# RWKV stage of a vision tower: two thirds of the mixes between the residual tiles, all squares on ScalarE, the short tile's products in column halves

## The chip, the cores and the metric

The kernel runs on 1 core of one Trainium2 chip. The metric is device time in microseconds of one execution, start to end; lower is better.

## What is computed

The whole program is a small vision tower: patches to 2304 tokens of 256 channels (64 images of 36 tokens), four RWKV layers, one attention block and eight experts. The change lies in the RWKV layers alone. One of them, cut to what matters:

```python
h = layernorm(x, ln1_w[l], ln1_b[l]); hh = time_shift(h)
xk = h * tmk[l] + hh * (1 - tmk[l])          # mixes of stream 0, 1, 2
xv = h * tmv[l] + hh * (1 - tmv[l])
xr = h * tmr[l] + hh * (1 - tmr[l])
k, v, sr = xk @ Wk.T, xv @ Wv.T, sigmoid(xr @ Wr.T)
x = x + (sr * wkv(time_decay[l], time_first[l], k, v)) @ Wo.T
h = layernorm(x, ln2_w[l], ln2_b[l]); hh = time_shift(h)
xk = h * cmk[l] + hh * (1 - cmk[l]); xr = h * cmr[l] + hh * (1 - cmr[l])
kf = square(relu(xk @ Wck.T))                # 1024 wide
x = x + sigmoid(xr @ Wcr.T) * (kf @ Wcv.T)
```

`wkv` is a running recurrence over the 36 tokens of an image, done with scans on VectorE.

## The kernel before

The 2304 tokens are cut into 4 chunks of 576 (16 images). A step is one chunk in one layer, so RWKV has 16 steps. Within a chunk, work by tokens goes over five tiles, four of 128 rows and a short one of 64 (`TILES`). Work by channels has 128 channels on the partitions, two blocks `b` of them, and 576 tokens in a row. Each engine has its own program, written out by hand in `step(s)`; semaphores (`Made`) join them. There is no scheduler: the order in the code is the order on the engine.

For step s (the next chunk's first half is done ahead, one step early):

- TensorE: `output(s)` multiplies `ys` by `Wo`, tile by tile, into the two banks of `ps_tok` (L743); then the key, value and receptance products of step s+1 (`keys`, L709), the transposes (L680), `channel_keys(s)` (f16 products into `ps_mat`, L761), `channel_gate(s)` (L772) and `channel_values(s)` (L782), eight accumulated products per tile.
- VectorE: `residual1(s)` adds the output product's tiles to X (L1029); statistics and normalising for step s and s+2 (L983, L997); `mix_b(s)` (L1035, L1043, L1080); then `scan(s+1)` (L1090 to L1129), which makes `ys` of step s+1. In the middle of the scan, `mix_a(s+2)` makes the difference `dh` (L1035, L1038) and all six mixes `xa` (three streams, two blocks; L1043).
- ScalarE: evictions of the keys and transposes, `channel_keys(s)`: eight blocks m of ReLU out of PSUM (L891), with the square of the even ones (L897) and, after m = 1 and m = 3, the exponentials of the scan (L880, L882); then the evictions of gate and values (L903, L909).
- GpSimd: the square of the four odd blocks (`squares`, L624), the roots for the norms, the low parts of the f16 weights (L632), and `residual2(s)` (L642, L650, L652), which adds the gated values to X.

`output(s+1)` waits for `ys_made` of s+1. `channel_values(s)` waits for both halves of the squares, `ck_sq[0]` and `ck_sq[1]`. A tile i of a product waits until the reader of tile i-2 has freed its bank (`free_tok`).

Of the kernel before, what the change touches and what calls it, by code (L numbers as in the profile page):

```python
# [22 lines left out]
TILES = [(0, 128), (128, 128), (256, 128), (384, 128), (512, 64)]  # L23
NT = len(TILES)
# [3 lines left out]
FB = FF // P  # L28
# [9 lines left out]
ALU = mybir.AluOpType  # L38
ACT = mybir.ActivationFunctionType
# [19 lines left out]
def later(step, k):  # L59
    return step[0], step[1] + k  # L60
# [301 lines left out]
def rwkv(nc, t, X, H0, ident, half_neg, used):  # L362
# [16 lines left out]
    with ExitStack() as ctx:  # L379
# [16 lines left out]
        pkv_a = sb("pkv_a", [P, 1, 5, NB])  # L396
# [4 lines left out]
        Wo = sb("Wo", [P, NB, D])  # L401
# [103 lines left out]
        ve1 = made("ve1", 1)  # L505
# [24 lines left out]
        def before2(buf):  # L530
            return buf[:, :, :].rearrange("p b (n t) -> p (b n) t", t=TP)[:, :, 0:T]

        with nc.Block() as block:
            @block.sync
            def _(sp):
# [47 lines left out]
            def _(pool):  # L583
# [12 lines left out]
                credit(pool, ve1, ve2, rs1_made, rs2_made, ck_sq[1], sigmoid, gated, res2)  # L596
# [22 lines left out]
                def squares(s):  # L619

                    pool.wait_ge(cv_ready.sem, cv_ready.at(later(s, -1)))
                    for m in range(1, FB, 2):
                        pool.wait_ge(ck_relu.sem, ck_relu.at(s, m + 1))
                        nc.gpsimd.tensor_tensor(kf[:, m, :], relu[:, 1, :], relu[:, 1, :], ALU.mult).then_inc(ck_sq[1].sem, 1)  # L624
# [38 lines left out]
            def _(pe):  # L663
# [61 lines left out]
                def bank_of(s, kind, i):  # L725

                    return (3 * NT * s[1] + kind * NT + i) % 2

                def free_tok(s, kind, i):
# [5 lines left out]
                    else:  # L735
                        wait(users[n // NT], s, n % NT + 1)

                def output(s):
                    wait(ys_made, s)
                    for i, (first, r) in enumerate(TILES):  # L740
                        free_tok(s, 0, i)
                        for b in range(NB):
                            a = nc.tensor.matmul(ps_tok[0:r, bank_of(s, 0, i), 0:D], ys[:, b, first:first + r], Wo[:, b, :],  # L743
                                                 start=(b == 0), stop=(b == NB - 1))
                        a.then_inc(wo_ready.sem, 1)

                def channel_keys(s):
                    wait(xk_high, s)
# [18 lines left out]
                def channel_gate(s):  # L767
                    wait(mixb, s, 4)
                    for i, (first, r) in enumerate(TILES):
                        free_tok(s, 1, i)  # L770
                        for b in range(NB):
                            a = nc.tensor.matmul(ps_tok[0:r, bank_of(s, 1, i), 0:D], xr[:, b, first:first + r],  # L772
                                                 Wcr[:, b, :], start=(b == 0), stop=(b == NB - 1))
                        a.then_inc(cr_ready.sem, 1)

                def channel_values(s):
                    for odd in range(2):
                        wait(ck_sq[odd], s)
                    for i, (first, r) in enumerate(TILES):
                        free_tok(s, 2, i)  # L780
                        for m in range(FB):
                            a = nc.tensor.matmul(ps_tok[0:r, bank_of(s, 2, i), 0:D], kf[:, m, first:first + r],  # L782
                                                 Wcv[:, m, :], start=(m == 0), stop=(m == FB - 1))
                        a.then_inc(cv_ready.sem, 1)
# [34 lines left out]

            @block.scalar  # L820
            def _(act):
                credit(act, t1_out, t2_out, a_out, e_out, ck_relu, ck_sq[0], xk_high, cr_out, cv_out)
# [62 lines left out]
                def channel_keys(s, ms):  # L885

                    for m in ms:
                        wait(ck_ready, s, m + 1)
                        wait(ck_sq[m % 2], s, m // 2) if m >= 2 else wait(ck_sq[m], later(s, -1))
                        dst = relu[:, m % 2, :].rearrange("p (h n) -> p h n", h=2)  # L890
                        nc.scalar.activation(dst, ps_mat[:, 2 * (m % 2):2 * (m % 2) + 2, 0:HALF], ACT.Relu  # L891
                                             ).then_inc(ck_relu.sem, 1)
                        if m % 2 == 0:
                            wait(ck_relu, s, m + 1)
                            if m == 0:
                                wait(cv_ready, later(s, -1))
                            nc.scalar.activation(kf[:, m, :], relu[:, 0, :], ACT.Square).then_inc(ck_sq[0].sem, 1)  # L897

                def channel_gate(s):
                    wait(res2, later(s, -1))  # L900
                    for i, (_, r) in enumerate(TILES):
                        wait(cr_ready, s, i + 1)
                        nc.scalar.activation(tr[0:r, i, :], ps_tok[0:r, (3 * NT * s[1] + NT + i) % 2, 0:D], ACT.Tanh,  # L903
                                             scale=0.5).then_inc(cr_out.sem, 1)

                def channel_values(s):
                    for i, (_, r) in enumerate(TILES):
                        wait(cv_ready, s, i + 1)
# [53 lines left out]
            def _(dve):  # L962
# [13 lines left out]
                def tile(s, i):  # L976
                    return s[1] % CHUNKS * NT + i
# [46 lines left out]

                def residual1(s):
                    for i, (_, r) in enumerate(TILES):
                        wait(wo_ready, s, i + 1)
                        x = X[0:r, tile(s, i), :]
                        nc.vector.scalar_tensor_tensor(out=x, in0=ps_tok[0:r, (3 * NT * s[1] + i) % 2, 0:D], scalar=0.5,  # L1029
                                                       in1=x, op0=ALU.mult, op1=ALU.add).then_inc(res1.sem, 1)  # L1030

                def differences(s, h, out_, done):

# [15 lines left out]
                def mix_a(s):  # L1049
                    if s[1] % CHUNKS == 0:  # L1050
                        layer = s[0] + s[1] // CHUNKS
                        if s[1] == CHUNKS:
                            wait(ex_made, later(s, -1))
                        nc.vector.tensor_copy(pkv_a[:], one(pk, layer, TMK, FIRST + 1)).then_inc(pka_copied, 1)
                        dve.wait_ge(pka_copied, layer * 3 + 1)
                        for b in range(NB):
                            nc.vector.tensor_scalar(wd[:, b, :], reset[:], pkv_a[:, 0, 3, b:b + 1], None, ALU.add
                                                    ).then_inc(pka_copied, 1)
                    if not (isinstance(s[0], int) and CHUNKS * s[0] + s[1] < 2):
                        wait(mixb, later(s, -2))  # L1060
# [1335 lines left out]
```

## Time and profile before

| | |
|---|---|
| median of 3 runs | 2002.6 us |
| lowest, highest | 2000.56, 2003.12 us |
| the profiled execution | 2005.4 us, of which the span in the trace is 2003.6 us |
| RWKV steps in the trace | from 186 to about 1257 us |
| granted TensorE clock, mean | 0.878 of full |

Every row below is of the profiled execution; times are microseconds from the start of its span. A float32 product of 256 columns shows as two records in the trace, each with a weight load (engine PEld), so the 40 products of `channel_values` are 80 records.

### The profile page before, as it was taken

To read this page: it belongs to the slowest core of one execution; us is meant where nothing else is said; L and a number is where in the kernel's file an instruction comes from. 1 tells how busy PE (TensorE), PEld (TensorE's weight loads), DVE (VectorE), ACT (ScalarE), POOL (GpSimd) and SP (SyncE) were. 2 spreads that over 40 slices of the span, in tenths; PEclk is the share of its full clock that TensorE was granted. 3 is DMA by queue.
4 is the path that set the end of the run, shared out by engine and by line. 5 is a ranking of instruction groups with operands and counts; after the bars stand their busy time and mean duration, and the time that the engine had idled before them with its cause. 6 is when DMAs were issued, how large, how long until landed. Compare 5 with 4: busy or idle time off the path is not lost. (4 is left out here: it accounts for less than half of the span.)

```text
span 2003.6 us, 25446 instructions
## 1 busy us (share of the span) xinstructions
PE 1500.5 (75%) x8784; PEld 1137.5 (57%) x8784; DVE 1388.8 (69%) x2423; ACT 639.2 (32%) x1245; POOL 635.2 (32%) x667
## 2 busy tenths in 40 slices
PE   6633888897889788988888897677868763999920
PEld 5422666675667566666666665455546442777720
DVE  4777888897888889888978883356574643554535
ACT  0012442244234324432442342122213223556500
POOL 1821322333333243223322332342534422000056
PEclk9856989998989899989989998798889885999965
DMA  4310000001000010000000000300000003233213
GB/s 171 142 59 11 11 1 16 5 7 44 1 1 17 6 38 11 1 16 6 20 18 0 1 1 0 137 1 1 23 2 24 6 19 137 98 108 136 81 58 96
DMA packets 31658, 76.65 MB, mean 38 GB/s; under 512 B 6328, under 2 KB 19000, under 8 KB 27832
## 3 DMA queue, kind: packets, MB, share of 16 engines
q1 hardware_dynamic: 27960, 65.77, 9.3%
q0 software_dynamic: 3584, 9.44, 1.6%
q8 instruction: 62, 1.02, 0.2%
q14 instruction: 52, 0.43, 0.1%
HBM read 58.68 MB, written 16.52 MB: 38 GB/s over the span
## 5 line engine op out<-in xcount | busy, mean ns | idle before, releaser
L782 PE MATMUL rw_ps_tok<-rw_Wcv,rw_kf 128*128 128x256 f32 (+1 forms) x1280 | 282.9, 381 | 0.0
L782 PEld LDWEIGHTS rw_ps_tok<-rw_Wcv,rw_kf 128*128 128x128 f32 (+1 forms) x1280 | 227.0, 179 | 54.8 <-issue 11.5
L761 PE MATMUL rw_ps_mat<-rw_xk,rw_Wcks 128*128 128x288 f16 x1536 | 217.6, 303 | 34.8 <-ACT rw_xk L916 17.4
L761 PEld LDWEIGHTS rw_ps_mat<-rw_xk,rw_Wcks 128*128 128x128 f16 x1536 | 153.3, 103 | 96.7 <-ACT rw_relu L891 22.0
L709 PE MATMUL rw_ps_mat<-rw_xa,rw_Wa 128*128 128x288 f32 x768 | 204.3, 425 | 4.6 <-DVE rw_xa L1043 4.6
L743 PE MATMUL rw_ps_tok<-rw_Wo,rw_ys 128*128 128x256 f32 (+1 forms) x320 | 109.6, 514 | 127.1 <-DVE rw_ys L1129 120.1
L624 POOL TENSOR_TENSOR rw_kf<-rw_relu 128x576 f32<-128x576 f32 x64 | 99.6, 1555 | 328.7 <-ACT rw_relu L891 328.7
L709 PEld LDWEIGHTS rw_ps_mat<-rw_xa,rw_Wa 128*128 128x128 f32 x768 | 149.4, 198 | 52.4 <-issue 10.5
L743 PEld LDWEIGHTS rw_ps_tok<-rw_Wo,rw_ys 128*128 128x128 f32 (+1 forms) x320 | 79.1, 257 | 157.3 <-DVE rw_ys L1129 79.6
L1122 DVE RECIPROCAL rw_BB<-rw_PP 128x1152 f32<-128x1152 f32 x16 | 117.5, 7341 | 0.0
L2219 PE MATMUL ep_ps_y<-ep_W2s,ep_hids 128*128 128x256 f16 (+1 forms) x960 | 108.3, 273 | 6.8 <-ACT ep_hids L2259 4.5
L909 ACT ACTIVATE rw_kv<-rw_ps_tok 128x256 f32<-128x256 f32 (+1 forms) x80 | 30.7, 383 | 251.1 <-PE rw_ps_tok L782 251.1
L870 ACT ACTIVATE rw_K<-rw_ps_mat 128x576 f32<-128x576 f32 x32 | 20.9, 652 | 274.1 <-PE rw_ps_mat L709 274.1
L2203 PE MATMUL ep_ps_h<-ep_xT,ep_W1s 128*128 128x288 f16 x768 | 102.5, 291 | 6.0 <-ACT ep_hids L2259 3.5
L2219 PEld LDWEIGHTS ep_ps_y<-ep_W2s,ep_hids 128*128 128x128 f16 (+1 forms) x960 | 94.2, 100 | 19.2 <-issue 10.4
L650 POOL TENSOR_TENSOR rw_kv<-rw_tr,rw_kv 128x512 f32<-128x512 f32 (+1 forms) x48 | 57.2, 1191 | 150.3 <-ACT rw_kv L909 150.3
L2299 DVE TENSOR_TENSOR ep_hids<-ep_hid,ep_hids 128x576 f16<-128x576 f32 x64 | 48.5, 758 | 73.8 <-ACT ep_hids L2259 73.8
L680 PE MATMUL rw_ps_t<-ident,rw_xn 128*128 128x128 f32 (+1 forms) x320 | 45.1, 274 | 71.8 <-DVE rw_xn L997 39.3
L1043 DVE SCALAR_TENSOR_TENSOR rw_xa<-rw_dh,rw_pkv_a,rw_h 128x576 f32<-128x576 f32 x96 | 96.6, 1073 | 0.8
L891 ACT ACTIVATE rw_relu<-rw_ps_mat 128x576 f32<-128x576 f32 x128 | 82.4, 644 | 45.6 <-PE rw_ps_mat L761 44.4
L1406 POOL TENSOR_TENSOR at_kbd<-at_QK,at_hmask 128x288 f32<-128x288 f32 x128 | 83.8, 686 | 30.3 <-PE at_ps_a L1501 24.0
L1029 DVE SCALAR_TENSOR_TENSOR X<-rw_ps_tok,X 128x256 f32<-128x256 f32 (+1 forms) x80 | 33.9, 423 | 84.6 <-PE rw_ps_tok L743 84.6
(210 smaller groups left out, 2983.5 us busy)
## 6 DMA issues: line engine op xcount, KB each, us to landing
ep_W<-in_W SPq DMA_DIRECT2D x16, 1024.0 KB, 6.5
tok_pT<-in_patchesT SPq DMA_DIRECT2D x4, 1728.0 KB, 12.1
tok_pR<-in_patches SPq DMA_DIRECT2D x4, 1536.0 KB, 15.6
exp_in<-at_zeros SPq DMA_DIRECT2D x4, 1152.0 KB, 7.8
rw_Wck<-in_Wck SPq DMA_DIRECT2D x16, 256.0 KB, 2.6
rw_Wcv<-in_Wcv SPq DMA_DIRECT2D x4, 1024.0 KB, 5.9
ep_xr<-exp_in SPq DMA_DIRECT2D x8, 512.0 KB, 4.0
exp_out<-ep_y SPq DMA_DIRECT2D x8, 512.0 KB, 3.1
```

The source lines that it names most:

```text
L624: nc.gpsimd.tensor_tensor(kf[:, m, :], relu[:, 1, :], relu[:, 1, :], ALU.mult).then_inc(ck_sq[1].sem, 1)
L650: nc.gpsimd.tensor_tensor(kv[0:r, of, :], tr[0:r, of, :], kv[0:r, of, :], ALU.mult).then_inc(gated.sem, 1)
L709: a = nc.tensor.matmul(ps_mat[:, 2 * dst_pair + h, 0:HALF], w(b), x(b)[:, h * HALF:(h + 1) * HALF], start=(b == 0), stop=(b == NB - 1))
L743: a = nc.tensor.matmul(ps_tok[0:r, bank_of(s, 0, i), 0:D], ys[:, b, first:first + r], Wo[:, b, :], start=(b == 0), stop=(b == NB - 1))
L761: a = nc.tensor.matmul(ps_mat[:, 2 * (m % 2) + h, 0:HALF], Wcks[:, w, b * FF + m * P:b * FF + (m + 1) * P], xk[:, x, b, h * HALF:(h + 1) * ...
L782: a = nc.tensor.matmul(ps_tok[0:r, bank_of(s, 2, i), 0:D], kf[:, m, first:first + r], Wcv[:, m, :], start=(m == 0), stop=(m == FB - 1))
L891: nc.scalar.activation(dst, ps_mat[:, 2 * (m % 2):2 * (m % 2) + 2, 0:HALF], ACT.Relu).then_inc(ck_relu.sem, 1)
L1043: nc.vector.scalar_tensor_tensor(out=dst, in0=dh[:, b, :], scalar=pack[:, 0, k, b:b + 1], in1=h[:, b, :], op0=ALU.mult, op1=ALU.add).then_ ...
L1122: nc.vector.reciprocal(tok2(BB), tok2(PP)).then_inc(inv_made.sem, 1)
L1406: a = nc.gpsimd.tensor_tensor(kbd[:, p % 2, i, b, :, :], k, m, ALU.mult)
L2203: a = nc.tensor.matmul(ps_h[:, 2 * (m % 2) + h, 0:HALF], W1s[:, c, w, b, m * P:(m + 1) * P], xT[:, c, x, b, h * HALF:(h + 1) * HALF], star ...
L2219: a = nc.tensor.matmul(ps_y[0:r, i % 2, 0:D], hids[:, x, m, first:first + r], W2s[:, c, w, m, :], start=(k == m == 0), stop=(k == 2 and m ...
```

## The change

Three things move. First, `mix_a` makes only the two mixes of stream 0 in the scan; the other four are made one by one in `residual1` of the step behind it, each just ahead of the wait for the output product's tile 0, 1, 2 and 3. Second, `squares` is gone from GpSimd: ScalarE squares every block behind its ReLU, so `ck_sq[1]` is counted there. Third, the short tile's products (output, gate, values) are written as two halves of 128 columns, the second to partitions 64 to 127 of the bank, and its three readers take two instructions of 64 rows by 128 columns where one took 64 by 256. The output product stands at the head of the step on TensorE before and after.

```diff
+        def parts(i):
+            r = TILES[i][1]
+            if r == P:
+                return [(slice(0, P), slice(0, D))]
+            assert 2 * r == P
+            return [(slice(h * r, (h + 1) * r), slice(h * D // 2, (h + 1) * D // 2)) for h in range(2)]
...
-                    squares(s)
...
+                def product(s, kind, i, x, w, depth):
+                    first, r = TILES[i]
+                    bank = bank_of(s, kind, i)
+                    for m in range(depth):
+                        for h, (rows, of) in enumerate(parts(i)):
+                            a = nc.tensor.matmul(ps_tok[rows, bank, 0:of.stop - of.start], x[:, m, first:first + r], w[:, m, of],
+                                                 start=(m == 0), stop=(m == depth - 1))
+                    return a
...
-                        if m % 2 == 0:
-                            wait(ck_relu, s, m + 1)
-                            if m == 0:
-                                wait(cv_ready, later(s, -1))
-                            nc.scalar.activation(kf[:, m, :], relu[:, 0, :], ACT.Square).then_inc(ck_sq[0].sem, 1)
+                        wait(ck_relu, s, m + 1)
+                        if m == 0:
+                            wait(cv_ready, later(s, -1))
+                        nc.scalar.activation(kf[:, m, :], relu[:, m % 2, :], ACT.Square).then_inc(ck_sq[m % 2].sem, 1)
...
                 def residual1(s):
                     for i, (_, r) in enumerate(TILES):
+                        if has(s, 1) and i < 4:
+                            mix_a_one(later(s, 1), 1 + i // 2, i % 2)
                         wait(wo_ready, s, i + 1)
...
-                    for stream in range(3):
-                        for b in range(NB):
-                            mix(h1, pkv_a, stream, xa[:, stream, b, :], b, mixa)
+                    for b in range(NB):
+                        mix_a_one(s, 0, b)
```

On VectorE the stretch from the middle of the scan to the residual of the next step. `xa` are the mixes, `EV` the first step of the scan's second half, `ys` its result, `X<-rw_ps_tok` the residual of one tile. Before:

```order
L1038 COPY rw_dh<-rw_h 128x32
L1043 SCALAR_TENSOR_TENSOR rw_xa<-rw_dh,rw_pkv_a,rw_h 128x576 x6
L1103 TENSOR_TENSOR rw_EV<-rw_E,rw_V 128x16x36
...
L1129 TENSOR_TENSOR rw_ys<-rw_K,rw_BB 128x1152
...
L1029 SCALAR_TENSOR_TENSOR X<-rw_ps_tok,X 128x256
L966 REGISTER_ALU
L1029 SCALAR_TENSOR_TENSOR X<-rw_ps_tok,X 128x256
```

And in the changed kernel:

```order
L1046 COPY rw_dh<-rw_h 128x32
L1051 SCALAR_TENSOR_TENSOR rw_xa<-rw_dh,rw_pkv_a,rw_h 128x576 x2
L1113 TENSOR_TENSOR rw_EV<-rw_E,rw_V 128x16x36
...
L1139 TENSOR_TENSOR rw_ys<-rw_K,rw_BB 128x1152
...
L1051 SCALAR_TENSOR_TENSOR rw_xa<-rw_dh,rw_pkv_a,rw_h 128x576
L970 REGISTER_ALU
L1036 SCALAR_TENSOR_TENSOR X<-rw_ps_tok,X 128x256
L1051 SCALAR_TENSOR_TENSOR rw_xa<-rw_dh,rw_pkv_a,rw_h 128x576
L970 REGISTER_ALU
L1036 SCALAR_TENSOR_TENSOR X<-rw_ps_tok,X 128x256
```

Four of the six mixes have moved from ahead of `EV` to behind `ys`, one ahead of each residual tile.

On ScalarE the first blocks of the channel keys. `relu` is the ReLU of one block, `kf` its square, `E` the exponentials of the scan. In the changed kernel:

```order
L892 ACTIVATE rw_relu<-rw_ps_mat 128x576
L897 ACTIVATE rw_kf<-rw_relu 128x576
L881 ACTIVATE rw_E<-rw_E 128x16x36 x2
L883 ACTIVATE rw_E<-rw_E 128x16x36
L824 REGISTER_ALU
L892 ACTIVATE rw_relu<-rw_ps_mat 128x576
L897 ACTIVATE rw_kf<-rw_relu 128x576
```

The square of block 1 now stands ahead of the first three exponentials; before, the row of `kf` ahead of them wasn't there.

## Rows read from the trace of the kernel before

**Rows 1.** Busy time by engine, RWKV steps: us, then busy us (x instructions), clock

```profile
280.00:1270.00 990.00, 825.34 (x4104) 627.32 (x4102) 811.14 (x1036) 358.40 (x698) 321.01 (x266) 0.92 0.04 13
```

**Rows 2.** Waits of the whole span: engine, line waited for: us, times, longest

```profile
PE rw_ps_tok L743 <- DVE rw_ys L1129: 120.1, 14, 31.8
...
DVE X L1029 <- PE rw_ps_tok L743: 84.6, 80, 2.2
```

**Rows 3.** Timeline of VectorE, one step: start, us, line, x count [idle before]

```profile
752.19 1.36 DVE L1035 TENSOR_TENSOR rw_dh<-rw_h 128x1150 f32<-128x1150 f32 x1 [3.99 <-ACT rw_h L839]
...
754.07 1.55 DVE L1043 SCALAR_TENSOR_TENSOR rw_relu<-rw_dh,rw_pkv_b,rw_h 128x576 f32<-128x576 f32 x2 [0.30 <-DVE rw_dh L1038]
755.54 1.54 DVE L1043 SCALAR_TENSOR_TENSOR rw_xr<-rw_dh,rw_pkv_b,rw_h 128x576 f32<-128x576 f32 x2
...
764.38 1.70 DVE L1097 SCALAR_TENSOR_TENSOR rw_E<-rw_K,rw_pkv_a,rw_PP 128x576 f32<-128x576 f32 x1
...
767.40 0.80 DVE L1097 SCALAR_TENSOR_TENSOR rw_E<-rw_K,rw_pkv_a,rw_PP 128x576 f32<-128x576 f32 x1
...
769.51 1.03 DVE L1038 COPY rw_dh<-rw_h 128x32 f32<-128x32 f32 x1
770.66 6.25 DVE L1043 SCALAR_TENSOR_TENSOR rw_xa<-rw_dh,rw_pkv_a,rw_h 128x576 f32<-128x576 f32 x6
776.83 1.16 DVE L1103 TENSOR_TENSOR rw_EV<-rw_E,rw_V 128x576 f32<-128x576 f32 x1
...
792.73 7.34 DVE L1122 RECIPROCAL rw_BB<-rw_PP 128x1152 f32<-128x1152 f32 x1
...
801.31 1.36 DVE L1129 TENSOR_TENSOR rw_ys<-rw_K,rw_BB 128x1152 f32<-128x1152 f32 x1
```

**Rows 4.** Timeline of TensorE, the same step and the last output product

```profile
732.48 7.26 PE L743 MATMUL rw_ps_tok<-rw_Wo,rw_ys 128*128 128x256 f32 x20 [7.06 <-DVE rw_ys L1129]
...
767.39 3.11 PE L761 MATMUL rw_ps_mat<-rw_xk,rw_Wcks 128*128 128x288 f16 x24 [1.27 <-ACT rw_relu L891]
...
778.40 17.68 PE L782 MATMUL rw_ps_tok<-rw_Wcv,rw_kf 128*128 128x256 f32 x80
802.72 6.29 PE L743 MATMUL rw_ps_tok<-rw_Wo,rw_ys 128*128 128x256 f32 x20 [6.64 <-DVE rw_ys L1129]
808.94 8.03 PE L709 MATMUL rw_ps_mat<-rw_xa,rw_Wa 128*128 128x288 f32 x32
...
1201.79 4.73 PE L743 MATMUL rw_ps_tok<-rw_Wo,rw_ys 128*128 128x256 f32 x20
```

**Rows 5.** Timeline of GpSimd, the same step: a square and parts of `residual2`

```profile
772.17 1.77 POOL L624 TENSOR_TENSOR rw_kf<-rw_relu 128x576 f32<-128x576 f32 x1 [1.70 <-ACT rw_relu L891]
...
786.15 1.82 POOL L650 TENSOR_TENSOR rw_kv<-rw_tr,rw_kv 128x512 f32<-128x512 f32 x1 [5.01 <-ACT rw_kv L909]
...
797.43 0.72 POOL L652 TENSOR_TENSOR X<-X,rw_kv 64x256 f32<-64x256 f32 x1
```

**Rows 6.** By line, 280 to 1270 us: min/median/max ns of one, first and last start

```profile
L1043 DVE SCALAR_TENSOR_TENSOR rw_xa<-rw_dh,rw_pkv_a,rw_h x78: 803/817/1746, 290.6 to 1114.3; 128x576 f32<-128x576 f32 x78
...
L1038 DVE COPY rw_dh<-rw_h x27: 196/200/1028, 289.5 to 1217.0; 128x32 f32<-128x32 f32 x27
```

**Rows 7.** Timeline of ScalarE, a block of the channel keys, then the last exponential

```profile
766.70 0.63 ACT L891 ACTIVATE rw_relu<-rw_ps_mat 128x576 f32<-128x576 f32 x1
767.37 0.68 ACT L897 ACTIVATE rw_kf<-rw_relu 128x576 f32<-128x576 f32 x1
...
769.63 0.67 ACT L882 ACTIVATE rw_E<-rw_E 128x576 f32<-128x576 f32 x1
```

**Rows 8.** The values' records by line (ns, as in rows 6), the short tile's loads

```profile
L782 PEld LDWEIGHTS rw_ps_tok<-rw_Wcv,rw_kf x1200: 132/190/190, 298.7 to 1256.5; 128*128 128x128 f32 x138, 128*64 128x64 f32 x34
L782 PE MATMUL rw_ps_tok<-rw_Wcv,rw_kf x1200: 379/379/483, 298.7 to 1256.7; 128*128 128x256 f32 x138, 128*64 128x256 f32 x34
...
792.41 3.21 PEld L782 LDWEIGHTS rw_ps_tok<-rw_Wcv,rw_kf 128*64 128x64 f32 x16 [0.33 <-issue]
```

More of the change, by code:

```diff
@@ L617, in step @@
                     residual2(s)
[L619 to L624, printed above, removed]
                 def low_pieces(s, qs):
@@ L741, in output @@
                         free_tok(s, 0, i)
-                        for b in range(NB):
-                            a = nc.tensor.matmul(ps_tok[0:r, bank_of(s, 0, i), 0:D], ys[:, b, first:first + r], Wo[:, b, :],
-                                                 start=(b == 0), stop=(b == NB - 1))
-                        a.then_inc(wo_ready.sem, 1)
+                        product(s, 0, i, ys, Wo, NB).then_inc(wo_ready.sem, 1)
                 def channel_keys(s):
@@ L770, in channel_gate @@
                         free_tok(s, 1, i)
[L771 to L774, printed above, removed]
+                        product(s, 1, i, xr, Wcr, NB).then_inc(cr_ready.sem, 1)
                 def channel_values(s):
@@ L780, in channel_values @@
                         free_tok(s, 2, i)
[L781 to L784, printed above, removed]
+                        product(s, 2, i, kf, Wcv, FB).then_inc(cv_ready.sem, 1)
                 def weights(sem_in, s):
@@ L821, in _ @@
             def _(act):
-                credit(act, t1_out, t2_out, a_out, e_out, ck_relu, ck_sq[0], xk_high, cr_out, cv_out)
+                credit(act, t1_out, t2_out, a_out, e_out, ck_relu, *ck_sq, xk_high, cr_out, cv_out)
                 wait = lambda m, s, j=None: act.wait_ge(m.sem, m.at(s, j))
@@ L902, in channel_gate @@
                         wait(cr_ready, s, i + 1)
-                        nc.scalar.activation(tr[0:r, i, :], ps_tok[0:r, (3 * NT * s[1] + NT + i) % 2, 0:D], ACT.Tanh,
-                                             scale=0.5).then_inc(cr_out.sem, 1)
+                        for rows, of in parts(i):
+                            a = nc.scalar.activation(tr[0:r, i, of], ps_tok[rows, (3 * NT * s[1] + NT + i) % 2, 0:of.stop - of.start],
+                                                     ACT.Tanh, scale=0.5)
+                        a.then_inc(cr_out.sem, 1)
                 def channel_values(s):
@@ L908, in channel_values @@
                         wait(cv_ready, s, i + 1)
-                        nc.scalar.activation(kv[0:r, i, :], ps_tok[0:r, (3 * NT * s[1] + 2 * NT + i) % 2, 0:D], ACT.Copy
-                                             ).then_inc(cv_out.sem, 1)
+                        for rows, of in parts(i):
+                            a = nc.scalar.activation(kv[0:r, i, of], ps_tok[rows, (3 * NT * s[1] + 2 * NT + i) % 2,
+                                                                            0:of.stop - of.start], ACT.Copy)
+                        a.then_inc(cv_out.sem, 1)
                 def high_keys_input(s):
@@ L1026, in residual1 @@
                     for i, (_, r) in enumerate(TILES):
+                        if has(s, 1) and i < 4:
+                            mix_a_one(later(s, 1), 1 + i // 2, i % 2)
                         wait(wo_ready, s, i + 1)
-                        x = X[0:r, tile(s, i), :]
-                        nc.vector.scalar_tensor_tensor(out=x, in0=ps_tok[0:r, (3 * NT * s[1] + i) % 2, 0:D], scalar=0.5,
-                                                       in1=x, op0=ALU.mult, op1=ALU.add).then_inc(res1.sem, 1)
+                        for rows, of in parts(i):
+                            x = X[0:r, tile(s, i), of]
+                            a = nc.vector.scalar_tensor_tensor(out=x, in0=ps_tok[rows, (3 * NT * s[1] + i) % 2, 0:of.stop - of.start],
+                                                               scalar=0.5, in1=x, op0=ALU.mult, op1=ALU.add)
+                        a.then_inc(res1.sem, 1)
                 def differences(s, h, out_, done):
@@ L1062, in mix_a, with mix_a_one @@
                     wait(a_ready, later(s, -1))
-                    for stream in range(3):
-                        for b in range(NB):
-                            mix(h1, pkv_a, stream, xa[:, stream, b, :], b, mixa)
+                    for b in range(NB):
+                        mix_a_one(s, 0, b)
+                def mix_a_one(s, stream, b):
+                    mix(h1, pkv_a, stream, xa[:, stream, b, :], b, mixa)
                 def mix_b(s):
@@ L1147, in _ @@
                 mix_a((0, 0))
+                for i in range(4):
+                    mix_a_one((0, 0), 1 + i // 2, i % 2)
                 norm1((0, 1))
```

2 lines of the change are left out of this document (1 added, 1 removed).

## The prediction, made before the changed kernel was run

> **What bounds the kernel now.** I read the busy time by stretch first. In the RWKV steps TensorE is busy 825 of 990 us and VectorE 811, so neither share decides it [rows 1]. The waits do. TensorE waits for `ys` 120.1 us in 14 waits; the longest, 31.8, is the first of all, and the other 13 make 88.3, or 6.8 us each [rows 2]. In the timeline that is the idle 7.06 and 6.64 us ahead of each output product [rows 4]. VectorE never waits for TensorE as long as that in one place: it waits for the output product's tiles, 84.6 us over 80 tiles, 5.3 us a step [rows 2], and some 4 us for the evicted transposes ahead of `dh` [rows 3]. So the end of a step is set by a chain in two legs: output product, keys and transposes on TensorE until `dh` can start, then `mix_b` and the scan on VectorE until `ys`. In the step shown, one output product starts at 732.48 and the next at 802.72 (70.2 us) [rows 4]; `dh` starts at 752.19, so 19.7 us are the first leg and 50.5 the second [rows 3]. TensorE has its values done at 796.08 (778.40 + 17.68) and is 6.6 us early [rows 4]. The 78 mixes between 290.6 and 1114.3 us are 13 steps; less the five mixes' time of the last, 12 periods take 819 us, 68.2 each [rows 6].
>
> **1. Four mixes leave the scan.** Six take 776.83 - 770.66 = 6.17 us there [rows 3]. A mix alone costs less: two of the same shape start 755.54 - 754.07 = 1.47 us apart, 0.735 each [rows 3]. Four clean ones are 2.94 us, and they leave the second leg of 15 scans (the one ahead of the loop and those of the first 14 steps): 15 x 2.94 = **44 us**.
>
> What hides them at their new place: VectorE's idle time between the output product's tiles, 5.3 us a step as long as that product runs slowly. It does so after TensorE's idle time: 7.26 and 6.29 us for the same 20 records that take 4.73 where TensorE came without a pause (1201.79) [rows 4]. If TensorE comes warm, a tile takes 0.9 us and a mix with its residual 0.735 + 0.42, so VectorE is late by a few tenths a tile. But the first leg doesn't hang on the residual alone: the transposes wait for the 8.03 us of keys behind the output product [rows 4], and VectorE has its statistics and norms done 3.99 us before `dh` can start [rows 3]. So it may be a microsecond or two late in the residual before that costs anything. A tile of the product waits for the residual two tiles back, which holds it to about 5.8 us (estimate: 4.73, and a wait of some 0.3 at three tiles) against 6.3 to 7.3 now. Bounds: nothing (it stays cold) to -1.3 us a step. I take -0.5 for 14 steps: **-7 us**. The keys of streams 1 and 2 now wait for mixes made in the residual, all done some 6.5 us after `ys`; their first product would start about 10 us after it. No new wait.
>
> **2. The squares leave GpSimd.** The less obvious half. Beside a square of 1.5 to 1.8 us on GpSimd [rows 5] a VectorE instruction that works in SBUF alone takes about 0.9 us longer: L1097 is 1.70 us at 764.38 and 0.80 at 767.40; the copy L1038 is 1.03 against a median of 0.20; and the mixes are 0.803 at least and up to 1.746 [rows 3, 6]. Per step: 0.90 + 0.83 + (6.17 - 6 x 0.735 = 1.76) = 3.49 us, one collision for each of the four squares. All lie in the second leg: 15 x 3.49 = **52 us**. What's moved has no such neighbour on ScalarE.
>
> On ScalarE a block becomes ReLU and square, 0.63 + 0.68 = 1.31 us [rows 7]. TensorE makes a block (12 f16 products) in 3.11 / 2 = 1.56 us [rows 4]. ScalarE alone keeps up, but three exponentials of 0.67 us stand behind block 1 and three behind block 3 [rows 7], and TensorE already loses 1.27 us there waiting for a ReLU [rows 4]. Two more squares ahead of block 4 and two behind it make `channel_keys` end 1.0 to 1.8 us later. The exponentials are late by one and by two squares, 0.7 and 1.4 us: the last ends at 771.7 instead of 770.3 [rows 7], while VectorE wants the first set at `EV`, which moves from 776.83 to 770.4, and the last 4 us behind that. This cost is TensorE's; it comes off its 6.8 us of slack and not off the time. The last square, 0.68 against 1.5 on GpSimd, is hidden by the gate's product.
>
> **3. Halves of the short tile.** Its 16 records in the values take 3.54 us (17.68 / 80 = 0.221 each) [rows 4]. Afterwards they are 32 of half the length. If two halves run side by side, the tile takes 1.77 us, and gate and output 0.44 instead of 0.88: -2.65 us a step. If one after the other, 0. If the loads (0.132 us at least [rows 8]) set the pace, 32 x 0.132 = 4.2: +0.7. If a load can't run under a product at all, 32 x (0.110 + 0.132) = 7.7, with gate and output +6.3 a step. I take the side-by-side value, since today's loads of this very tile start under the running products and take 3.21 us in all, with only 0.33 us of pause where 128 columns change to 64 [rows 8]. Either way this lies on TensorE and is off the path while slack is left, apart from 0.2 to 0.4 us in the output product, which the extra eviction instruction eats.
>
> The Trainium skill (TensorE: Matmul & The Clock Gate, The mechanism) has a rule against this edit: a weight load overlaps a running product only when their row groups differ, and both halves use all rows. Here a load of the same rows runs under each product (the 16 loads of rows 8 keep the pace of the products), so for this kernel the trace speaks against the rule; by the rule the sum would lose the 6.3 us a step above.
>
> **4. GpSimd's other work shifts.** `residual2` ends 2.1 us after the values now (798.15) [rows 5], well ahead of `ys`. With TensorE's pause nearly gone, its last instructions come to lie beside the multiply that makes `ys` and the first mixes: one or two collisions of 0.9 us. In return its first pair (786.15), which now slows VectorE, falls under the reciprocal, 7.34 us wherever it stands [rows 3]. Bounds -1.9 to +1.8 a step; I take +0.8: **+12 us**. The last two steps have no scan behind them and win only halves and a colder pause less: **-3 us**.
>
> Sum: -44 - 7 - 52 + 12 - 3 = -94 us. From the profiled 2005.4 us that is 1911; it lies 2.8 us over the median of the runs, so I give **1908 us**. TensorE check: slack 6.8, less the 6.4 of parts 1 and 2, less 1.5 for ScalarE, plus 2.65 and about 1 for the product: some 2.5 us are left, so VectorE stays the bound, narrowly.
>
> **The rivals.**
> - *TensorE becomes the bound.* Without the halves' gain and with a cold product, slack is 6.8 - 6.4 - 1.8 = -1.4 us: 14 x 1.4 = 20 us less gain, **1928**. For it: how close the two engines come. Against: part 3's rows.
> - *The collisions only move.* GpSimd's `residual2` (five ops of over 1 us a step) finds other victims, and nothing is won by part 2: 1908 + 52 = **1960**. For it: 45 such ops stay. Against: squares are half of what collides, and the reciprocal takes 7.3 us of any shift for nothing.
> - *Loads aren't hidden* (+6.3 on TensorE): slack 6.8 + 1 - 1.5 - 6.3 = 0, so steps stay as long as now: **2000**.
> - *Slower: every change of half drains TensorE.* A record then costs the 0.379 us that it takes from its start to its end [rows 8] instead of 0.110: 32 x 0.379 = 12.1 in the values, +8.6, and +2.1 in gate and in output, +12.9 a step. TensorE would set the step at 6.6 us over today's: 14 x 6.6 + 2 x 13 = +118: **2120**. It decides as soon as the halves cost over 6.3 us a step.
>
> The Trainium skill (TensorEngine Tiling (Array Packing), Key Properties) bears on the last: changing the tiling mode, not just the tile, drains TensorE, while tiles of one mode run independently. Both halves are of one mode, so by that rule the drain comes once a tile; the 0.33 us pause agrees.
>
> **How the numbers follow.** Forecast, 1885 to 1925: 0.62. TensorE the bound, 1925 to 1945: 0.16. Collisions only move: 0.10. Loads not hidden: 0.04. Drain: 0.04. Better than 1885 (all of part 4 a gain): 0.04. The range 1885 to 1945 holds 0.78. Faster by over 0.2% (about what a measurement of this kernel tells from no change): 0.93; within it 0.03; slower 0.04.
>
> **What would show it.** The period between output products falls from 68 us to 60 to 63. The mixes and L1097 stand near 0.81 us. TensorE's wait for `ys` falls from 6.8 to 1 to 3 us. The short tile's share of the values halves. The six mixes' stretch ahead of `EV` is about 1.5 us. Wrong would be: a wait of ScalarE's or of `EV` for the exponentials, a long wait of TensorE for ReLU, `dh` starting later after `ys` than now.

## The result, and the profile after

The changed kernel takes 1867.2 us (median; 1865.5 to 1873.2 over 4 runs) against 2002.9 of the kernel before: a ratio of 0.9326, 95% interval 0.9312 to 0.9340. That is 135.7 us less. The forecast was 1908 us and a range of 1885 to 1945: the direction was right, but the time is 41 us below the forecast and 18 us below the range's lower end.

Busy time and clock of the RWKV steps after (columns as in [rows 1]); the granted clock is 0.97 where it was 0.92:

```profile
280.00:1060.00 780.00, 702.74 (x4056) 547.82 (x4055) 698.62 (x964) 364.93 (x723) 220.71 (x184) 0.97 0.04 13
```

The waits of the whole span, as in [rows 2]:

```profile
PE rw_ps_tok L744 <- DVE rw_ys L1139: 28.9, 1, 28.9
...
PE rw_ps_mat L768 <- ACT rw_relu L892: 28.2, 30, 1.1
DVE X L1036 <- PE rw_ps_tok L744: 27.2, 16, 4.3
```

Of the waits for `ys` (88 us in 13 of them before, besides the first) none is left. TensorE, which the forecast left 2.5 us of pause a step, comes to its output product when `ys` is already there. Its wait for ReLU grew from 12.3 us (20 waits in the profile before) to 28.2: 1.0 us a step over the 16 steps, the low end of the 1.0 to 1.8 forecast.

The timeline of VectorE over one step, for comparison with [rows 3]:

```profile
240.26 1.36 DVE L1139 TENSOR_TENSOR rw_ys<-rw_K,rw_BB 128x1152 f32<-128x1152 f32 x1
241.54 1.83 DVE L1051 SCALAR_TENSOR_TENSOR rw_xa<-rw_dh,rw_pkv_a,rw_h 128x576 f32<-128x576 f32 x1
243.40 0.42 DVE L1036 SCALAR_TENSOR_TENSOR X<-rw_ps_tok,X 128x256 f32<-128x256 f32 x1
243.74 1.37 DVE L1051 SCALAR_TENSOR_TENSOR rw_xa<-rw_dh,rw_pkv_a,rw_h 128x576 f32<-128x576 f32 x1
...
258.44 1.36 DVE L1043 TENSOR_TENSOR rw_dh<-rw_h 128x1150 f32<-128x1150 f32 x1 [2.18 <-ACT rw_h L840]
...
268.89 0.82 DVE L1107 SCALAR_TENSOR_TENSOR rw_E<-rw_K,rw_pkv_a,rw_PP 128x576 f32<-128x576 f32 x1
...
273.13 0.20 DVE L1046 COPY rw_dh<-rw_h 128x32 f32<-128x32 f32 x1
273.65 1.55 DVE L1051 SCALAR_TENSOR_TENSOR rw_xa<-rw_dh,rw_pkv_a,rw_h 128x576 f32<-128x576 f32 x2 [0.32 <-DVE rw_dh L1046]
275.12 0.75 DVE L1113 TENSOR_TENSOR rw_EV<-rw_E,rw_V 128x576 f32<-128x576 f32 x1
...
284.92 1.54 DVE L1127 SCALAR_TENSOR_TENSOR rw_K<-rw_E,rw_AA 128x1152 f32<-128x1152 f32 x1
286.38 1.35 DVE L1128 SCALAR_TENSOR_TENSOR rw_PP<-rw_PP,rw_E 128x1152 f32<-128x1152 f32 x1
...
288.92 7.34 DVE L1132 RECIPROCAL rw_BB<-rw_PP 128x1152 f32<-128x1152 f32 x1
...
297.51 1.36 DVE L1139 TENSOR_TENSOR rw_ys<-rw_K,rw_BB 128x1152 f32<-128x1152 f32 x1
```

L1107, the copy and the two mixes are at their clean 0.82, 0.20 and 0.78 us, and the mixes' stretch ahead of `EV` is 1.47 us, as forecast. What was not forecast is L1128 at 1.35 us: its counterpart in the profile before has a median of 2.42. Most of the collisions that are left stand at the other end: the first two mixes of the residual, 1.83 and 1.37 us.

TensorE in the same step, for comparison with [rows 4]:

```profile
241.85 3.16 PE L744 MATMUL rw_ps_tok<-rw_Wo,rw_ys 128*128 128x256 f32 x12
245.50 1.85 PE L744 MATMUL rw_ps_tok<-rw_Wo,rw_ys 128*128 128x256 f32 x12 [0.49 <-DVE X L1036]
247.28 8.03 PE L709 MATMUL rw_ps_mat<-rw_xa,rw_Wa 128*128 128x288 f32 x32
...
275.63 3.11 PE L768 MATMUL rw_ps_mat<-rw_xk,rw_Wcks 128*128 128x288 f16 x24 [1.11 <-ACT rw_relu L892]
...
283.03 15.95 PE L744 MATMUL rw_ps_tok<-rw_Wcv,rw_kf 128*128 128x256 f32 x96
298.92 1.99 PE L744 MATMUL rw_ps_tok<-rw_Wo,rw_ys 128*128 128x256 f32 x8
```

The values take 15.95 us instead of 17.68: 1.73 us less, so the halves run side by side (forecast 1.77). The output product takes 5.5 us with one wait of 0.49 us for a residual.

GpSimd beside it, for comparison with [rows 5]:

```profile
290.75 1.26 POOL L650 TENSOR_TENSOR rw_kv<-rw_tr,rw_kv 128x512 f32<-128x512 f32 x1 [5.49 <-ACT rw_kv L912]
292.09 1.27 POOL L652 TENSOR_TENSOR X<-X,rw_kv 128x512 f32<-128x512 f32 x1
297.65 2.34 POOL L650 TENSOR_TENSOR rw_kv<-rw_tr,rw_kv 128x512 f32<-128x512 f32 x1 [4.29 <-ACT rw_kv L912]
```

The first pair of `residual2` now lies wholly beside the reciprocal (288.92 to 296.26). The multiply of the second pair starts 0.14 us after the one that makes `ys` (297.51), and of these two it is GpSimd's that gets longer, 2.34 us instead of 1.27, while `ys` keeps its 1.36. So it is in nine of the fourteen steps (GpSimd's multiply starts 0.1 to 0.4 us later and takes 2.0 to 2.3 us), and `ys` takes no more than 1.36 us in any of the fourteen. In e2 below it is the other way round: there a GpSimd instruction is already running when `ys` starts, and `ys` takes 2.30 us in every one of the fourteen steps. Of e2, GpSimd and VectorE:

```profile
550.99 2.26 POOL L644 TENSOR_TENSOR X<-X,rw_kv 128x512 f32<-128x512 f32 x1
```

```profile
552.16 2.30 DVE L1120 TENSOR_TENSOR rw_ys<-rw_K,rw_BB 128x1152 f32<-128x1152 f32 x1
```

**Where the time went.** I take the two legs of the forecast from each trace: from the start of an output product to `dh`, and from `dh` to the end of `ys`; and, third, by how much `ys` is done before the next output product starts. Means over the first fourteen steps (us). The last column but one is what VectorE's instructions of the second leg take over the shortest of their form, which the trace shows only beside a GpSimd instruction.

| kernel | step | to `dh` | `dh` to `ys` | `ys` early | of it beside GpSimd | time |
|---|---|---|---|---|---|---|
| before | 68.25 | 18.45 | 49.73 | 0.07 | 6.8 | 2002.9 |
| changed | 59.13 | 17.09 | 40.58 | 1.46 | 0.6 | 1867.2 |
| e1 mixes alone | 63.50 | 17.97 | 45.46 | 0.07 | 5.9 | 1933.4 |
| e2 squares alone | 61.59 | 16.34 | 45.14 | 0.11 | 2.2 | 1913.4 |
| e3 halves alone | 68.10 | 18.22 | 49.82 | 0.07 | 6.9 | 1998.1 |
| e4 all but halves | 60.99 | 17.10 | 40.48 | 3.42 | 0.6 | 1899.4 |
| e5 all but mixes | 61.86 | 16.76 | 44.90 | 0.20 | 2.0 | 1912.0 |
| e6 all but squares | 64.51 | 18.02 | 46.42 | 0.07 | 6.4 | 1949.8 |
| e7 before, one wait more | 66.00 | 18.20 | 47.73 | 0.07 | 5.0 | 1971.0 |
| e8 changed, pieces early | 58.63 | 16.62 | 40.13 | 1.88 | 0.6 | 1860.7 |
| e9 e8, two mixes first | 59.33 | 17.16 | 40.02 | 2.14 | 0.5 | 1873.8 |
| e10 e9, one square back | 60.85 | 18.46 | 41.95 | 0.44 | 2.4 | 1893.1 |

Before less changed: 14 x 1.36 = 19 us in the first leg, 14 x 9.15 = 128 in the second, and 14 x 1.39 = 19 given back because `ys` now waits for TensorE; 128 us in all. Not all of the 19 is work of TensorE: ahead of the first output products of the second and third layer, where its loop over the layers begins anew, TensorE is idle for 2.57 and 2.86 us though `ys` has been there for 3 us, and the trace shows nothing that it waits for. The first of the two:

```profile
417.42 5.34 PE L744 MATMUL rw_ps_tok<-rw_Wo,rw_ys 128*128 128x256 f32 x16 [2.57 <-issue]
```

Another 5.7 come before the first output product (186.3 to 180.7 us; half of it is work ahead of RWKV's mixes that differs between the two executions), 5 from the last two steps and what follows.

### The profile page after: what moved, and what is told of

Same layout as the page of the kernel before. It is cut to its first block and busy times, and to the rows that moved or that the text cites. A ratio compares the mean times of both kernels' runs of the same rounds, so it can differ in the third digit from the quotient of the medians.

```text
span 1865.4 us, 26210 instructions
## 1 busy us (share of the span) xinstructions
PE 1432.6 (77%) x9168; PEld 1102.4 (59%) x9168; DVE 1314.6 (70%) x2439; ACT 682.4 (37%) x1341; POOL 552.0 (30%) x603
## 5 line engine op out<-in xcount | busy, mean ns | idle before, releaser
L744 PE MATMUL rw_ps_tok<-rw_Wcv,rw_kf 128*128 128x256 f32 (+1 forms) x1536 | 255.2, 345 | 0.0
L768 PE MATMUL rw_ps_mat<-rw_xk,rw_Wcks 128*128 128x288 f16 x1536 | 213.8, 300 | 49.7 <-ACT rw_relu L892 28.2
L744 PEld LDWEIGHTS rw_ps_tok<-rw_Wcv,rw_kf 128*128 128x128 f32 (+1 forms) x1536 | 220.9, 172 | 34.0 <-issue 8.3
L642 POOL TENSOR_SCALAR rw_tr<-rw_tr 128x512 f32<-128x512 f32 (+1 forms) x48 | 74.1, 1555 | 431.4 <-ACT rw_tr L904 431.1
L744 PE MATMUL rw_ps_tok<-rw_Wo,rw_ys 128*128 128x256 f32 (+1 forms) x384 | 80.2, 374 | 42.5 <-DVE rw_ys L1139 28.9
L650 POOL TENSOR_TENSOR rw_kv<-rw_tr,rw_kv 128x512 f32<-128x512 f32 (+1 forms) x48 | 64.5, 1344 | 134.5 <-ACT rw_kv L912 134.5
L744 PEld LDWEIGHTS rw_ps_tok<-rw_Wo,rw_ys 128*128 128x128 f32 (+1 forms) x384 | 56.3, 182 | 65.4 <-issue 36.8
L2215 PEld LDWEIGHTS ep_ps_h<-ep_xT,ep_W1s 128*128 128x128 f16 x768 | 72.0, 99 | 35.6 <-ACT ep_hids L2271 13.0
L897 ACT ACTIVATE rw_kf<-rw_relu 128x576 f32<-128x576 f32 x128 | 87.5, 684 | 4.3
```

The costliest lines, as they stand in the source:

```text
L642: nc.gpsimd.tensor_scalar(tr[0:r, of, :], tr[0:r, of, :], 0.5, 0.5, ALU.mult, ALU.add).then_inc(sigmoid.sem, 1)
L650: nc.gpsimd.tensor_tensor(kv[0:r, of, :], tr[0:r, of, :], kv[0:r, of, :], ALU.mult).then_inc(gated.sem, 1)
L744: a = nc.tensor.matmul(ps_tok[rows, bank, 0:of.stop - of.start], x[:, m, first:first + r], w[:, m, of], start=(m == 0), stop=(m == depth - 1))
L768: a = nc.tensor.matmul(ps_mat[:, 2 * (m % 2) + h, 0:HALF], Wcks[:, w, b * FF + m * P:b * FF + (m + 1) * P], xk[:, x, b, h * HALF:(h + 1) * ...
L897: nc.scalar.activation(kf[:, m, :], relu[:, m % 2, :], ACT.Square).then_inc(ck_sq[m % 2].sem, 1)
L2215: a = nc.tensor.matmul(ps_h[:, 2 * (m % 2) + h, 0:HALF], W1s[:, c, w, b, m * P:(m + 1) * P], xT[:, c, x, b, h * HALF:(h + 1) * HALF], star ...
```

## The experiments

Theory A: a step lasts as long as the longer of two chains, VectorE's and TensorE's, and VectorE's second leg is its own work plus what GpSimd's instructions add. Theory B: most of the gain is TensorE's, whose output product is shorter after a short pause ("warm") and whose other work is shortened by the halves.

**One part alone.** e1 takes the hunks of `residual1`, `mix_a` and the start; e2 those of `squares` and `channel_keys`; e3 those of `parts`, `product` and its readers. The cores of them:

```diff
# e1
+                        if has(s, 1) and i < 4:
+                            mix_a_one(later(s, 1), 1 + i // 2, i % 2)
# e2
-                        if m % 2 == 0:
...
+                        nc.scalar.activation(kf[:, m, :], relu[:, m % 2, :], ACT.Square).then_inc(ck_sq[m % 2].sem, 1)
# e3
+            return [(slice(h * r, (h + 1) * r), slice(h * D // 2, (h + 1) * D // 2)) for h in range(2)]
```

> The kernel before with the mixes moved into the residual, nothing else. Theory A (a step lasts as long as the longer of two chains, and VectorE's second leg, from dh to the end of ys, is its work plus what GpSimd's instructions add beside it): four clean mixes leave the second leg, 2.94 us a step, the squares still add 3.5 us a step, now on other victims, and residual2 comes a little closer to the reciprocal: second leg 49.7 - 2.9 - (0 to 1) = 46 to 47 us, time 1945 to 1962 us. Theory B (what the change won came mostly from TensorE being warm at the output product and from the halves): with 3 us less of pause TensorE is still cold, so only about 44 us or less: 1960 to 1985 us.

Measured: 1933.4 us, ratio 0.9673 (0.9651 to 0.9696). Better than theory A's lower end. The second leg lost 4.3 us a step: 2.9 are the four mixes, 0.9 is GpSimd's (6.8 to 5.9), and 0.5 is a shorter wait for ScalarE's `xk`.

> The kernel before with all squares on ScalarE, nothing else. Theory A: the 52.8 us that VectorE loses beside the squares go, and 3.5 us less in the scan also brings part of residual2 under the reciprocal: second leg 49.7 - 3.8 - (0 to 2) = 44 to 46 us, time 1925 to 1950 us. Rival (the collisions only move to residual2's instructions): second leg 49 us or more, time 1985 to 2003 us. Theory B: up to 2 us a step lost again on TensorE, 1990 us and over.

Measured: 1913.4 us, ratio 0.9565 (0.9543 to 0.9587), again below the forecast of theory A; the rival is out. The second leg lost 4.6 us a step, all of it what GpSimd had added (6.8 to 2.2). But the first leg lost 2.1 as well, which theory A had left out. It belongs to theory B, though B's own forecast for this run was 1990 us and over: after pauses of at most 1.9 us TensorE's output product takes 4.7 us in 13 of these 14 steps, where it took 6.3 to 7.4 after pauses of 6.3 to 7.5. VectorE's lines over 280 to 1060 us, of the kernel before, then of e1, then of e2 (busy us, mean ns of one):

```profile
L1097 DVE SCALAR_TENSOR_TENSOR rw_E<-rw_K,rw_pkv_a,rw_PP 128x576 f32<-128x576 f32 x24 | 30.2, 1258 | 0.0
L1117 DVE SCALAR_TENSOR_TENSOR rw_K<-rw_E,rw_AA 128x1152 f32<-128x1152 f32 x12 | 29.1, 2421 | 0.0
L1118 DVE SCALAR_TENSOR_TENSOR rw_PP<-rw_PP,rw_E 128x1152 f32<-128x1152 f32 x11 | 23.4, 2127 | 0.0
```

```profile
L1101 DVE SCALAR_TENSOR_TENSOR rw_E<-rw_K,rw_pkv_a,rw_PP 128x576 f32<-128x576 f32 x24 | 30.1, 1256 | 0.0
L1122 DVE SCALAR_TENSOR_TENSOR rw_PP<-rw_PP,rw_E 128x1152 f32<-128x1152 f32 x13 | 18.6, 1428 | 0.0
L1121 DVE SCALAR_TENSOR_TENSOR rw_K<-rw_E,rw_AA 128x1152 f32<-128x1152 f32 x13 | 17.5, 1345 | 0.0
```

```profile
L1088 DVE SCALAR_TENSOR_TENSOR rw_E<-rw_K,rw_pkv_a,rw_PP 128x576 f32<-128x576 f32 x24 | 19.4, 810 | 0.0
L1108 DVE SCALAR_TENSOR_TENSOR rw_K<-rw_E,rw_AA 128x1152 f32<-128x1152 f32 x13 | 18.1, 1391 | 0.0
L1109 DVE SCALAR_TENSOR_TENSOR rw_PP<-rw_PP,rw_E 128x1152 f32<-128x1152 f32 x13 | 17.5, 1345 | 0.0
```

The first line of each is a victim of the squares: it is clean in e2 alone. The other two (L1117 and L1118 of the kernel before) stood beside `residual2`: a scan that is 3 us ahead of the values, for whatever reason, brings them from 2421 and 2127 ns to 1345 to 1428. That is part of the gain which the forecast had as a loss, and only part: with either part alone `residual2` mostly finds other victims. Over the 14 second legs it adds about 43 us before, 36 in e1, 32 in e2 (13 of them to `ys`), and 9 in the changed kernel.

> The kernel before with the short tile's products in halves, nothing else. Theory A: TensorE's values are 1.7 us shorter and its pause ahead of the output product 1.7 us longer, since VectorE sets the step; only the last two steps gain, 2 to 5 us, and residual2's last pair ends earlier without effect: 1995 to 2001 us. Theory B: halves pay 2.6 us a step, 1960 us.

Measured: 1998.1 us, ratio 0.9978 (0.9965 to 0.9991), as theory A has it and not theory B. TensorE's pauses just get longer.

**All but one part.** In e4 `parts` returns one piece for the short tile too:

```diff
-            if r == P:
-                return [(slice(0, P), slice(0, D))]
+            if True:
+                return [(slice(0, r), slice(0, D))]
```

> The changed kernel with the short tile in one piece again. Theory A: in the changed kernel TensorE comes first to its output product in about half the steps and ys is 1.5 us early on average, so 1.7 us more of values and some 0.4 each in gate and output lengthen most steps by 1 to 2.5 us: 1885 to 1902 us. Rival (VectorE is still the only bound, as the prediction had it): 1867 to 1875 us.

Measured: 1899.4 us, ratio 0.9497 (0.9479 to 0.9514): 32 us over the changed kernel. Without the halves `ys` is 3.42 us early on average: TensorE is the bound of nearly every step. The same edit is worth 4 us alone and 32 behind the other two.

In e5 `mix_a` makes all six mixes and `residual1` none; in e6 `squares` is back on GpSimd; both keep the rest of the change.

> The changed kernel with all six mixes back in the scan. Theory A: the second leg is 2.9 us longer than in the changed kernel (40.6) and VectorE alone sets the step, so the leads of 1.5 us a step go first: 14 x (2.9 + 0 to 2 of residual2's collisions - 1.5) and one scan ahead of the loop: 1895 to 1930 us. Theory B: only the clock of the output product is lost, 1 to 2 us a step: 1885 to 1895 us.

Measured: 1912.0 us, ratio 0.9549 (0.9526 to 0.9573), in theory A's range. Beside e2 it shows that the halves win nothing as long as VectorE is the bound (1913.4 and 1912.0).

> The changed kernel with the odd squares back on GpSimd. Theory A: four collisions of 0.9 us a step return to the second leg, and with the scan later residual2 slides out from under the reciprocal in part: 14 x (3.5 + 0 to 2 - 1.5): 1900 to 1945 us. Rival (squares cost only because the mixes stood beside them, and the mixes have left): two collisions a step at most, 1870 to 1885 us.

Measured: 1949.8 us, ratio 0.9733 (0.9715 to 0.9750). Over theory A's range by 5 us, and 16 us slower than e1, which has the same mixes and no halves. So the halves cost 16 us there. Two things go with it in the traces: TensorE's pause is 5.0 to 7.4 us instead of 2.0 to 4.8 (mean clock 0.880 against 0.893 for the whole span), and `residual2`'s multiplies cost VectorE 15.0 us in the second legs instead of 8.2, since the last of the values come earlier and their gating meets the scan; its additions and gates cost less and the low parts of the weights more, so that GpSimd adds 6 us more in all. The fourteen steps are 14 us longer. In the ten that don't begin a layer the first legs are 4.9 us longer, all of it in the output product (6.6 us against 6.1 on average), and the second legs 6.5, of which GpSimd adds 6.1; the other four steps make up 2.8.

**The disputed cost by itself.** e7 is the kernel before with a wait on GpSimd:

```diff
                 def residual2(s):
...
+                    if has(s, 1):
+                        pool.wait_ge(nu_made.sem, nu_made.at(later(s, 1)))
                     for q, tiles in enumerate(GROUPS):
```

> The kernel before with one wait added on GpSimd: the multiplies and additions of residual2 wait until VectorE has the numerator of the next step, so that they run beside the reciprocal. Nothing is left out. Theory A: residual2's multiplies and additions add 28 us to VectorE before (12.8 and 15.4), in the scan ahead of the reciprocal; they go, though the third pair may end 1 us later: 1970 to 1985 us, L1117 and L1118 at 1.35 us and the reciprocal still 7.34. Rival (the port is only shared out anew: other victims, or the reciprocal itself gets longer): 2000 to 2005 us.

Measured: 1971.0 us, ratio 0.9840 (0.9822 to 0.9858): 32 us for one wait that does no work. GpSimd and then VectorE in one of its steps:

```profile
766.40 1.27 POOL L652 TENSOR_TENSOR rw_kv<-rw_tr,rw_kv 128x512 f32<-128x512 f32 x1 [9.75 <-DVE rw_K L1122]
767.74 1.27 POOL L654 TENSOR_TENSOR X<-X,rw_kv 128x512 f32<-128x512 f32 x1
768.97 1.27 POOL L652 TENSOR_TENSOR rw_kv<-rw_tr,rw_kv 128x512 f32<-128x512 f32 x1
770.32 1.26 POOL L654 TENSOR_TENSOR X<-X,rw_kv 128x512 f32<-128x512 f32 x1
```

```profile
762.28 1.34 DVE L1119 SCALAR_TENSOR_TENSOR rw_K<-rw_E,rw_AA 128x1152 f32<-128x1152 f32 x1
763.55 1.35 DVE L1120 SCALAR_TENSOR_TENSOR rw_PP<-rw_PP,rw_E 128x1152 f32<-128x1152 f32 x1
764.82 1.34 DVE L1122 TENSOR_TENSOR rw_K<-rw_K,rw_EV 128x1152 f32<-128x1152 f32 x1
766.08 7.34 DVE L1124 RECIPROCAL rw_BB<-rw_PP 128x1152 f32<-128x1152 f32 x1
```

Four instructions of 1.27 us run beside the reciprocal, and neither they nor it take longer. The time is in theory A's range, at its lower end. So collisions of this pair of engines are not only shared out anew: there is a place in the step, 7.3 us long, where they cost nothing.

**Looking for a better version.** e8 is the changed kernel with this on ScalarE:

```diff
                     if has(s, 1):
-                        keys(later(s, 1), range(4))
-                    high_pieces(s, range(2, PIECES))
+                        keys(later(s, 1), (0, 1))
+                        high_pieces(s, (2,))
+                        keys(later(s, 1), (2,))
+                        high_pieces(s, (3,))
+                        keys(later(s, 1), (3,))
+                    else:
+                        high_pieces(s, range(2, PIECES))
```

> The changed kernel with the high parts of weight pieces 2 and 3 made by ScalarE between the key evictions, where it is idle 1.29 us each time, instead of ahead of the second transposes' evictions in the first step of a layer. Theory A: dh of those four steps starts about 1.2 us earlier and both chains with it: 4 x 1.2 = 5 us, 1862 us. Rival (the low parts on GpSimd then slow VectorE's norms, or TensorE isn't held there): 1867 us.

Measured: 1860.7 us, ratio 0.9309 (0.9285 to 0.9334), an interval that overlaps the changed kernel's. Both effects that were expected are in the trace: `dh` of the four steps that begin a layer starts 1.4 us earlier (17.5 us after the output product against 18.9), and GpSimd's low parts now slow VectorE's norms, by 8 us in 14 steps against 1. Both kernels ran once more side by side.

> The changed kernel once more, as the measure for the next one on the same chip: 1867 us.

> The kernel of e8 once more. If its 5 us are real, 1861 to 1863 us beside it; if they were the chip's or the runs' spread, 1867 us.

Measured: 1870.3 (0.9349; 0.9328 to 0.9371) and 1863.3 us (0.9297; 0.9285 to 0.9310). The intervals don't meet: the piece order wins 7 us, and e8 is the fastest kernel of this study.

e9 is e8 with two mixes ahead of tile 0, and e10 is e9 with the square of block 3 on GpSimd:

```diff
# e9
-                        if has(s, 1) and i < 4:
-                            mix_a_one(later(s, 1), 1 + i // 2, i % 2)
+                        if has(s, 1) and i < 3:
+                            for j in ((0, 1), (2,), (3,))[i]:
+                                mix_a_one(later(s, 1), 1 + j // 2, j % 2)
```

> The kernel of e8 with two mixes ahead of the residual's tile 0 and one each ahead of tiles 1 and 2. Theory A: ys is there 0.3 to 3.3 us before TensorE can take it, so the second mix is free at tile 0 and TensorE's waits for a residual (5.2 us in all, 14 times) and part of the mixes' lateness go, 0.3 us a step: 1855 us. Rival (in the steps where VectorE is just in time the first residual is later by what the others gain): 1861 us, no change.

> The kernel of e9 with the square of block 3 alone back on GpSimd, ahead of the second set of exponentials. Theory A (both engines are at their limit): ScalarE reaches block 4 earlier by 0.7 us and TensorE loses that much less at its ReLU, against one collision of 0.9 us on VectorE, whose lead is 1.9 us on average but only 0.3 in five steps: between -6 and +3 us of e9. Rival (TensorE alone sets the step by now): -10 us.

Measured: 1873.8 us (0.9356; 0.9344 to 0.9369) and 1893.1 us (0.9455; 0.9433 to 0.9476). Both are worse than either theory had them. In e9 it is the first leg (17.16 us against 16.62), in the steps where `ys` is just in time. VectorE, GpSimd and TensorE in one of these:

```profile
830.38 3.56 DVE L1057 SCALAR_TENSOR_TENSOR rw_xa<-rw_dh,rw_pkv_a,rw_h 128x576 f32<-128x576 f32 x2
```

```profile
829.58 2.01 POOL L650 TENSOR_TENSOR rw_kv<-rw_tr,rw_kv 128x512 f32<-128x512 f32 x1 [4.29 <-ACT rw_kv L912]
831.67 1.66 POOL L652 TENSOR_TENSOR X<-X,rw_kv 128x512 f32<-128x512 f32 x1
```

```profile
834.45 2.93 PE L744 MATMUL rw_ps_tok<-rw_Wo,rw_ys 128*128 128x256 f32 x16 [1.62 <-DVE X L1042]
```

Two mixes beside the end of `residual2` take 3.56 us instead of 1.55, and TensorE waits 1.62 us for the residual. With these two runs, one mix ahead of a tile is the better; other splits weren't tried.

In e10 the one square on GpSimd costs VectorE 12.4 us over 14 steps, 0.9 each, as expected. But the second leg is 1.8 us longer than in e8, since the later scan meets `residual2` again (33.7 us beside GpSimd in the second legs against 8.0). The first is 1.8 us longer too, and that is the output product: it takes 7.1 us on average against 5.3, TensorE now pausing for 1.7 to 3.2 us ahead of nine of these 14 products. One collision of 0.9 us a step cost 19 us over e9.

## Why the prediction was wrong, point by point

**What bounds the kernel.** Right. e3 shows that TensorE had slack, and e1 and e2 that VectorE's leg sets the step.

**Part 1, mixes.** The 2.94 us a step are there: the second leg without what GpSimd adds was 49.73 - 6.83 = 42.90 us and is 40.58 - 0.64 = 39.94, 2.96 less. The first leg was taken at -0.5 us a step and measured -1.36, a little past the better bound (-1.3): 12 us more. As e2 shows (-2.1 with no mix in the residual), the warm output product is worth more than that, and the mixes, with what GpSimd adds to them (11 us in the 14 first legs), eat some of it.

**Part 2, squares.** Right in mechanism and size: in the traces the squares add 49.9 us to these 14 second legs before and nothing after; the forecast was 3.49 x 14 = 48.9. ScalarE's price was at the low end.

**Part 3, halves.** Right: side by side, 1.73 us in the values. The rule of the Trainium skill (TensorE: Matmul & The Clock Gate, The mechanism) that a load overlaps only with another row group would have had the short tile longer; the trace has it half as long. The same section also lets a load into the background weight buffer run ahead, which the prediction left out; these traces agree with that case, though they don't show the buffer.

**Part 4, GpSimd's other work: the step that failed.** I put the shift at +0.8 us a step, bounds -1.9 to +1.8. In these second legs `residual2` cost VectorE 43.1 us before (13.1 beside L642, 15.0 each beside L650 and L652) and costs 8.9 after: -2.4 us a step, outside the bounds, instead of +0.8. That is 46 us, more than the whole miss. Two errors in one term. First, the price of the collisions that come. The one with `ys` does come, in nine of the fourteen steps, but `ys` starts first and loses nothing; GpSimd's multiply pays. Those with the first mixes come too: `residual2` adds 9 us to them, 0.6 a step. They fall behind `ys`, partly beside TensorE's first tile; how much of the 9 us reaches the time no run shows. Counted in full they would make the term -1.8 us a step, just inside its better bound, and the miss in it 37 us. Second, what could be won: I took one pair of victims, though all the long instructions of `residual2` (six of about 1.27 us a step, not five, and 96 in all, not 45) shift against the scan, by the 6.4 us of parts 1 and 2. e7 shows the price by itself: moving the multiplies and additions alone is worth 32 us on the kernel before.

The Trainium skill (SBUF — State Buffer, Who interferes with whom) says that a VectorE instruction with two inputs in SBUF contends with a GpSimd instruction that reads SBUF, and that one with a single input outside the two-port modes does not. Here the trace agrees: the scalar-tensor-tensor instructions L1117 and L1118 took up to 2.42 us beside GpSimd and 1.34 without, and the reciprocal 7.34 us with and without. By that rule the reciprocal was the place to look for in advance; the forecast saw it, but counted on it for one pair of instructions only.

**The TensorE check.** It left TensorE 2.5 us of pause. With the second leg 3.5 us shorter than forecast (40.58 us against 49.73 - 6.43 + 0.8 = 44.1) none was left: `ys` is 1.46 us early on average, which gives 19 us back, 5.4 of them at the two turns of TensorE's loop. The rival "TensorE becomes the bound" did come true, but below the forecast's time and not above it. It is what makes the parts fall short of their sum: alone they win 69, 89 and 4 us, together 136 and not 162.

**Other rivals.** "The collisions only move" is out by e2; "loads aren't hidden" and the drain are out by the 15.95 us of the values. Sum of the misses: -46 (part 4), -12 (first leg), +19 (TensorE), and about -5 in smaller ones (2 behind the fourteen steps, 1 in the squares, 2.5 that GpSimd's low parts of the weights no longer add to the second legs): -44 us on the 94 forecast, for 138 in the profiled executions.

## What to carry to other kernels

When work leaves a chain, list what ran beside the rest of that chain and where it will lie afterwards, instruction by instruction: the shift itself can be worth as much as the work. Look for a long instruction on the bound engine that its neighbour's work doesn't slow, and let that work run there, if need be with a wait that does nothing else. And try a part on the engine that isn't the bound last, behind the others: here it was worth 4 us alone, 32 behind both others, nothing clear behind the squares (e5 against e2), and cost 16 behind the mixes. Where two engines get in each other's way, look also at which instruction starts first.

## What the runs showed of the hardware

- A wait added to GpSimd made the kernel 32 us faster (e7).
- A VectorE mix of 0.81 us can take 3.16 us beside GpSimd, where it meets two instructions in a row, not only 0.9 us more. The changed kernel, VectorE in the first step of a layer:

```profile
892.81 3.16 DVE L1051 SCALAR_TENSOR_TENSOR rw_xa<-rw_dh,rw_pkv_a,rw_h 128x576 f32<-128x576 f32 x1
```

- Beside a GpSimd instruction that is already running, the multiply that makes `ys` took 2.30 us (e2); with a GpSimd multiply starting 0.1 to 0.4 us behind it, it took its 1.36 us and GpSimd's took 2.0 to 2.3 us instead of 1.27 (changed kernel).
- The float32 output product took 6.3 to 7.4 us after pauses of 6.3 to 7.5 us (before), and 4.3 to 5.7 us after none (changed kernel; once 7.1, where it waited 2.3 us for the residual behind the mix above); over the RWKV steps the granted clock rose from 0.92 to 0.97.
- TensorE was idle for 2.57 and 2.86 us at the two turns of its loop over the layers, with nothing to wait for in the trace (changed kernel).
